# Two-layer graph network: score products of head pairs on the row halves, and a new task order in the attention loop

## What was changed

On PE, the scores of the two heads of a pair are issued together, one row tile at a time, with the matmuls of the two heads alternating; each head reads its own 64 of the 128 rows. The tiles of a pair are spread over two iterations. The score banks now rotate over four banks, and the query projections use bank 0 alone (the first bank 7). The filler work of an iteration is cut in two parts, and the second half of the first output row tile moves behind the loop. On DVE the normalisation of head h moves from the end of iteration h to the start of iteration h+1, behind the weight split and the query eviction, and the order inside an iteration becomes score, (output remainder), probability remainder, for each of three tiles. On ACT it becomes probability copy, (output copy), exponential, for each of three tiles.

```diff
--- before.py
+++ after.py
@@ -61,6 +61,23 @@
 FT_ORDER = [6, 7, 0, 1, 2, 3, 4, 5]
 
 BQ, BK, BV, BIQ, BIK, RMSW = range(6)
+
+
+def evac_bank(g):
+
+    if g == Q2_:
+        return 7
+    return 0 if Q2_ < g < O0 else evac_number(g) % 2
+
+
+def score_bank(h, r):
+
+    free = [1, 2, 3, 4]
+    for p in range(h // 2 + 1):
+        a0, b0, a1, b1 = free
+        banks = ((a0, a1, a0), (b0, b1, a1))
+        free = [b0, b1, a0, a1]
+    return banks[h % 2][r]
 
 
 def evac_number(g):
@@ -508,7 +525,7 @@
 
                 n = evac_number(g)
                 eng.wait_ge(proj_done, n + 1)
-                eng.activation(dst, bank[n % 2][:, 0:N], ACT.Identity, bias=bias).then_inc(evac_hi, 1)
+                eng.activation(dst, bank[evac_bank(g)][:, 0:N], ACT.Identity, bias=bias).then_inc(evac_hi, 1)
 
             def count_same(j):
 
@@ -582,18 +599,13 @@
                                bias=neg_max[:, h, r:r + 1], accum_out=row_sum[:, h, r:r + 1]).then_inc(exp_done, 1)
 
             for h in range(H0 + 1):
-                if h >= 2:
-                    out_hi(h - 2)
-                if h >= 1:
-                    prob_hi(h - 1, 0)
-                    prob_hi(h - 1, 1)
-                if h < H0:
-                    exponential(h, 0)
-                if h >= 1:
-                    prob_hi(h - 1, 2)
-                if h < H0:
-                    exponential(h, 1)
-                    exponential(h, 2)
+                for i in range(NT):
+                    if h >= 1:
+                        prob_hi(h - 1, i)
+                    if h >= 2 and i == 0:
+                        out_hi(h - 2)
+                    if h < H0:
+                        exponential(h, i)
                 if (t := tile_ahead(h)) is not None:
                     evac(Q2_ + t, q2_hi[:, t % 2, :], colv[:, BIQ, t:t + 1])
                 if (g := chunk_ahead(h)) is not None:
@@ -724,7 +736,7 @@
 
                 n = evac_number(g)
                 eng.wait_ge(evac_hi, n + 1)
-                eng.scalar_tensor_tensor(out=dst, in0=bank[n % 2][:, 0:N], scalar=bias, in1=hi.bitcast(F32),
+                eng.scalar_tensor_tensor(out=dst, in0=bank[evac_bank(g)][:, 0:N], scalar=bias, in1=hi.bitcast(F32),
                                          op0=ALU.add, op1=ALU.subtract).then_inc(evac_lo, 1)
 
             def dedupe(j):
@@ -857,31 +869,29 @@
 
             def score(h, r):
 
-                eng.wait_ge(qk_done, NT * h + r + 1)
-                eng.tensor_tensor_reduce(s_buf[:, h % 2, r, :], bank[2 + r][:, 0:N], mask[:, r, :], -SCALE0,
+                eng.wait_ge(qk_done, 2 * NT * (h // 2) + 2 * r + h % 2 + 1)
+                eng.tensor_tensor_reduce(s_buf[:, h % 2, r, :], bank[score_bank(h, r)][:, 0:N], mask[:, r, :], -SCALE0,
                                          -FAR, ALU.add, ALU.min, neg_max[:, h, r:r + 1]).then_inc(s_ready, 1)
 
+            def normalise(h):
+
+                eng.wait_ge(exp_done, NT * (h + 1))
+                link(eng.reciprocal(inv_sum[:, h, :], row_sum[:, h, :]))
+                for r in range(NT):
+                    ins = eng.tensor_scalar(s_buf[:, h % 2, r, :], s_buf[:, h % 2, r, :], inv_sum[:, h, r:r + 1],
+                                            None, ALU.mult)
+                ins.then_inc(p_ready, 1)
+
             for h in range(H0 + 1):
-                if h >= 2:
-                    out_lo(h - 2)
                 if h >= 1:
-                    prob_lo(h - 1, 0)
-                if h < H0:
-                    score(h, 0)
-                if h >= 1:
-                    prob_lo(h - 1, 1)
-                if h < H0:
-                    score(h, 1)
-                    score(h, 2)
-                if h >= 1:
-                    prob_lo(h - 1, 2)
-                if h < H0:
-                    eng.wait_ge(exp_done, NT * (h + 1))
-                    link(eng.reciprocal(inv_sum[:, h, :], row_sum[:, h, :]))
-                    for r in range(NT):
-                        ins = eng.tensor_scalar(s_buf[:, h % 2, r, :], s_buf[:, h % 2, r, :], inv_sum[:, h, r:r + 1],
-                                                None, ALU.mult)
-                    ins.then_inc(p_ready, 1)
+                    normalise(h - 1)
+                for i in range(NT):
+                    if h < H0:
+                        score(h, i)
+                    if h >= 2 and i == 0:
+                        out_lo(h - 2)
+                    if h >= 1:
+                        prob_lo(h - 1, i)
                 if (t := tile_ahead(h)) is not None:
                     evac(Q2_ + t, q2_lo[:, t % 2, :], q2_hi[:, t % 2, :], colv[:, BIQ, t:t + 1])
                 if (g := chunk_ahead(h)) is not None:
@@ -1076,17 +1086,17 @@
             def free_bank(g):
                 n = evac_number(g)
                 if n >= 2:
-                    eng.wait_ge(evac_lo, n - 1)
+                    eng.wait_ge(evac_lo, n - 1 if g < Q2_ + 2 else n)
 
             def project(g, src, kts, inputs_evac=None):
 
-                b = bank[evac_number(g) % 2][:, 0:N]
+                b = bank[evac_bank(g)][:, 0:N]
                 for kt in kts:
                     if inputs_evac is not None:
                         eng.wait_ge(evac_lo, inputs_evac + kt + 1)
                     mm = product(b, chunk(g, slice(kt * P, kt * P + P)), (src[0][:, kt, :], src[1][:, kt, :]),
                                  kt == 0, kt == FT - 1)
-                if kts[-1] == FT - 1:
+                if kts and kts[-1] == FT - 1:
                     mm.then_inc(proj_done, 1)
 
             def keyrows(j):
@@ -1147,26 +1157,29 @@
                 wait_chunk(g)
                 free_bank(g)
                 project(g, (xT_hi, xT_lo), every)
+            eng.wait_ge(idx_ready, EG)
             wait_chunk(Q2_)
-            free_bank(Q2_)
             project(Q2_, (a_hi, a_lo), every, evac_number(Q0))
             eng.wait_ge(v2_lo_ready, 6)
-            eng.wait_ge(idx_ready, EG)
 
             wait_chunk(Q2_ + 1)
             free_bank(Q2_ + 1)
             project(Q2_ + 1, (a_hi, a_lo), every[:3])
 
-            def scores(h):
-
-                t = h // 2
-                eng.wait_ge(evac_lo, evac_number(Q2_) + t + 1)
-                for r in range(NT):
-                    if h >= 1:
-                        eng.wait_ge(s_ready, NT * (h - 1) + r + 1)
-                    q = (q2_hi[rows(h), t % 2, r * P:r * P + P], q2_lo[rows(h), t % 2, r * P:r * P + P])
-                    product(bank[2 + r][:, 0:N], q, (k2_hi[rows(h), t, :], k2_lo[rows(h), t, :]), True, True) \
-                        .then_inc(qk_done, 1)
+            def scores(t, r):
+
+                used = [(6 * t - 2, 6 * t - 1), (6 * t - 3, 6 * t), (6 * t + 1, 6 * t + 2)][r]
+                if max(used) > 0:
+                    eng.wait_ge(s_ready, max(used))
+                if r == 0:
+                    eng.wait_ge(evac_lo, evac_number(Q2_) + t + 1)
+                n = slice(r * P, r * P + P)
+                for i, (q, k) in enumerate(((q2_hi, k2_hi), (q2_hi, k2_lo), (q2_lo, k2_hi))):
+                    for h in (2 * t, 2 * t + 1):
+                        mm = eng.matmul(bank[score_bank(h, r)][:, 0:N], q[rows(h), t % 2, n], k[rows(h), t, :],
+                                        start=(i == 0), stop=(i == 2))
+                        if i == 2:
+                            mm.then_inc(qk_done, 1)
 
             def turn(k, i):
 
@@ -1197,39 +1210,51 @@
                     mm = product(bank[2 * r + c], a, chunk(O0 + kt, slice(512 * c, 512 * c + 512)), kt == 0, kt == FT - 1)
                 return mm
 
+            def filler(h, part):
+
+                if h == 0:
+                    project(Q2_ + 1, (a_hi, a_lo), every[3:] if part == 0 else [])
+                elif h < H0 - 3:
+                    t = (h + 3) // 2
+                    if h % 2 == 1 and part == 0:
+                        wait_chunk(Q2_ + t)
+                        free_bank(Q2_ + t)
+                    first = 4 * ((h + 1) % 2) + 2 * part
+                    project(Q2_ + t, (a_hi, a_lo), every[first:first + 2])
+                elif h < H0 and part == 0:
+                    kt = h - (H0 - 3)
+                    wait_chunk(O0 + kt)
+                    if kt == 0:
+                        eng.wait_ge(evac_lo, evac_number(Q2_ + FT - 1) + 1)
+                    output_part(kt, 0, [0])
+                elif h == H0 - 1:
+                    wait_chunk(O0 + 3)
+                    output_part(3, 0, [0])
+                elif h == H0:
+                    for kt in range(2 * part, 2 * part + 2):
+                        output_part(kt, 1)
+
+            scores(0, 0)
+            scores(0, 1)
             for h in range(H0 + 1):
                 if h >= 1:
                     turn(h - 1, 0)
                     turn(h - 1, 1)
-                if h < H0:
-                    scores(h)
-                else:
-                    output_part(0, 1)
+                    filler(h, 0)
+                ahead = (h + 1) // 2
```

(30 more changed lines are left out.)

## The program it belongs to

```
def _L0_gnn_ref(x, edge_index, edge_type, edge_type_weights, wq, bq, wk, bk, wv, bv, wiq, biq, wik, bik, wiv, biv, wo, bo):
    N, OUT_F, H, D = 384, 1024, 16, 64
    q = x @ wq.T + bq
    k = x @ wk.T + bk
    v = x @ wv.T + bv
    q2 = (q @ wiq.T + biq).reshape(N, H, D).transpose(1, 0, 2)
    k2 = (k @ wik.T + bik).reshape(N, H, D).transpose(1, 0, 2)
    v2 = (v @ wiv.T + biv).reshape(N, H, D).transpose(1, 0, 2)
    mask = _build_mask(edge_index, edge_type, edge_type_weights, x.dtype)
    scale = 1.0 / np.sqrt(D).astype(np.float32)
    scores = jnp.einsum('hnd,hmd->hnm', q2, k2) * scale + mask[None]
    attn = jax.nn.softmax(scores, axis=-1)
    out = jnp.einsum('hnm,hmd->hnd', attn, v2)
    out = out.transpose(1, 0, 2).reshape(N, OUT_F)
    return out @ wo.T + bo
...
    x = _layernorm(x + _L0_gnn_ref(...), axis=-1)
    x = _layernorm(x + _L1_gnn_ref(x, edge_index, ...), axis=-1)
    return x
```

## The kernel as it stood

| | |
|---|---|
| median of 3 runs | 505.97 us (504.15 to 510.65) |
| the profiled execution, its time | 507.72 us |
| the profiled execution, its span | 505.8 us |
| PE busy | 437.9 us (87%) |
| DVE busy | 365.1 us (72%) |
| ACT busy | 256.9 us (51%) |
| POOL busy | 218.4 us (43%) |
| mean granted PE clock | 0.945 of full |
| chain that ended last | PE 73%, DVE 13%, ACT 5%, DMA 3% |

### One profiled run, no edit

How to read it: one execution, slowest core, us unless ns; L and a number is a source line. 1 busy time by engine, 2 the same in 40 slices (tenths; PEclk the granted TensorE clock), 3 DMA queues, 4 the chain that set the end, 5 groups by cost and what they waited for, 6 DMA issues and landing times.

```text
span 505.8 us, 7511 instructions
## 1 busy us (share of the span) xinstructions
PE 437.9 (87%) x2604; PEld 410.2 (81%) x2604; DVE 365.1 (72%) x773; ACT 256.9 (51%) x568; POOL 218.4 (43%) x187
## 2 busy tenths in 40 slices
PE   4999999999999988999999999988799999400394
PEld 3899888999999987899999988868699999400383
DVE  4798687786444488688888885677678778748757
ACT  4554444554333333576666664406466666406842
POOL 7120135474432297777787831000066666710000
PEclk9999999999999999799999999999899999855598
DMA  8899963235434466333433342791000000063003
GB/s 277 286 256 245 416 219 118 92 125 167 126 126 126 125 211 129 52 43 44 43 42 44 42 137 83 250 409 50 0 3 2 1 1 2 1 236 138 1 1 124
DMA packets 26047, 60.58 MB, mean 120 GB/s; under 512 B 12832, under 2 KB 13856, under 8 KB 25504
## 3 DMA queue, kind: packets, MB, share of 16 engines
q1 hardware_dynamic: 14160, 55.29, 32.9%
q0 software_dynamic: 11856, 4.89, 7.5%
HBM read 50.76 MB, written 9.40 MB: 119 GB/s over the span
## 4 chain that ended last, share of the span: by engine, by line
PE 73%; DVE 13%; ACT 5%; DMA 3%; issue 2%; POOL 2%; SPq 1%; DVEq 0%; POOLq 0%; ACTq 0%
PE psum L1064 18%; PE psum L1066 18%; PE psum L1065 18%; PE psum L1276 7%; PE psum L1277 7%; DVE w_lo L720 3%; PE psum L1179 3%; PE psum L1100 2%; DMA w_raw<-in_w_stream 2%; POOL tab_score L493 2%; ACT p L667 1%; PE psum L1306 1%; DMA sc<-tab_score 1%; DVE m L1000 1%; DVE stats L902 1%
## 5 line engine op out<-in xcount | busy, mean ns | idle before, releaser
L456 POOL DMA_INDIRECT tab_mask<-wedge,idx x51 | 54.8, 1075 | 98.3 <-DMA tab_mask<-wedge,idx 81.2
L476 POOL DMA_INDIRECT tab_count<-same,idx x51 | 83.7, 1641 | 23.1 <-DMA tab_count<-same,idx 12.9
L720 DVE TENSOR_TENSOR w_lo<-w_raw,w_hi 128x1024 fp32r<-128x1024 f32 x55 | 74.2, 1351 | 21.4 <-ACT w_hi L505 20.2
L1064 PE MATMUL psum<-xT_hi,w_hi 128*128 128x384 f32 x192 | 66.8, 348 | 10.3 <-DVE w_lo L761 6.6
L1276 PE MATMUL psum<-lr_hi,onehot 128*128 128x260 f32 x306 | 74.0, 285 | 0.0
L1277 PE MATMUL psum<-lr_lo,onehot 128*128 128x260 f32 x306 | 74.0, 284 | 0.0
L1065 PE MATMUL psum<-xT_lo,w_hi 128*128 128x384 f32 x192 | 65.5, 341 | 0.0
L1066 PE MATMUL psum<-xT_hi,w_lo 128*128 128x384 f32 x192 | 65.4, 341 | 0.0
L505 ACT ACTIVATE w_hi<-w_raw 128x1024 fp32r<-128x1024 f32 x55 | 57.7, 1051 | 10.9 <-DMA w_raw<-in_w_stream 8.0
L493 POOL DMA_INDIRECT tab_score<-score_e,idx x51 | 52.0, 1019 | 23.4 <-DVE score_e L973 11.4
L1276 PEld LDWEIGHTS psum<-lr_hi,onehot 128*128 128x128 f32 x306 | 58.4, 191 | 0.0
(11 more groups left out here) (202 smaller groups left out, 1080.9 us busy)
## 6 DMA issues: line engine op xcount, KB each, us to landing
w_raw<-in_w_stream SPq DMA_DIRECT2D x60, 512.0 KB, 3.5
tab_score<-far SPq DMA_DIRECT2D x2, 2304.0 KB, 15.7
src_row<-in_srcL SPq DMA_DIRECT2D x1, 3264.0 KB, 13.4
dst_row<-in_dstL SPq DMA_DIRECT2D x1, 3264.0 KB, 19.9
sc<-tab_score SPq DMA_DIRECT2D x4, 768.0 KB, 9.3
xT_raw<-in_xT SPq DMA_DIRECT2D x4, 384.0 KB, 4.9
xn<-in_x SPq DMA_DIRECT2D x1, 1536.0 KB, 16.5
sc<-tab_score SPq DMA_DIRECT2D x4, 384.0 KB, 4.4
```

Of the source, the lines that this page charges most:

```text
L456: eng.indirect_dma_start(tab_mask[i], bass.IndirectOffsetOnAxis(ap=idx0[:, t:t + 1].bitcast(U32), axis=0), wedge[:, t:t + 1], None).then_i ...
L476: eng.indirect_dma_start(tab_count[t % 2], bass.IndirectOffsetOnAxis(ap=idx1[:, t:t + 1].bitcast(U32), axis=0), same[:, t:t + 1], None, co ...
L720: eng.tensor_tensor(w_slot(w_lo, wo_lo, down_lo, g), w_raw[:, g % RAW, :], w_slot(w_hi, wo_hi, down_hi, g).bitcast(F32), ALU.subtract).the ...
L1064: eng.matmul(dst, a[0], b[0], start=start, stop=False)
```

## Timing with the edit

The kernel now needs 7.5% more time.

The changed kernel takes 544.17 us (median of 4 runs, 543.07 to 549.94) against 507.9 us (median of 4 runs, 504.15 to 510.65): a ratio of 1.0748, 95% interval 1.0699 to 1.0797. The profiled execution took 544.22 us, its span is 542.4 us (before: 507.72 and 505.8).

What follows compares the result with a forecast made beforehand. PE limited the loop before; the change closes a longer ring through the engines. Seven odd and six even heads take about 112 us where 85 were, taken as 20 to 27 us more: 529 us, range 514 to 542.

Steps and rivals of the forecast that it cites:

- long ring of waits: Sixteen-head loop: normalisation behind weight split or query eviction closes a ring through the engines, about 9.3 us odd, 7.8 even heads.
- the sum outside thirteen regular iterations: Loop start and end: four half output parts moved behind the loop cost some 2.5 us; the start gains about as much.
- The terms listed: Durations along one head's ring, first transposes to normalisation; even heads swap in six projection matmuls (1.0) and query eviction (1.2).
- One base: Loop before the change: seven odd and six even heads took 85 us, against about 112 us after.
- an allowance: Loop: some hand-overs between engines overlap, so the loss was taken as 20 to 27 us.
- The gain on TensorE: Score products in the loop: two heads side by side on row halves remove half of nine steps, about 0.76 us a head.
- The strongest way to the other side: Loop: engines run ahead, DVE's 5.7 to 5.9 us a head sets the pace, 497 us; faster by over 2%: chance 0.06.

## Afterwards

### Why the prediction was wrong in its size

**The direction and the main mechanism held.** The forecast was slower by about 23 us, to 529 us (514 to 542), because the moved normalisation closes a long ring of waits through all three engines. The change made it slower by 36 us, to 544.2 us. The main cause of the measured outcome is that VectorE now normalises a head behind two pieces of side work in its queue: the weight split (ScalarE's rounded copy of a weight chunk, then VectorE's remainder) and the query eviction (the same two steps for a projected query tile). Both wait for ScalarE's half, done only after the third exponential, and the transposes of the next iteration wait for the normalisation. Moving only this block in the kernel before, with nothing else of the change, gave 541.3 us (ratio 1.073, 1.064 to 1.081); putting only this block back in the changed kernel gave 519.0 us (ratio 1.028, 1.020 to 1.037). The two do not add up to the change; each kernel has its own longest ring, and the granted clock differed from run to run.

**The step that failed is the sum outside thirteen regular iterations, put at zero.** It said that the output parts moved behind the loop cost 2.5 us, that the start of the loop gains about as much, and it counted the ring only up to head 13. The start lost instead. The first normalisation also stands behind a query eviction and a weight split now, and starts 8.3 us after the first score product where it was 4.0: +4.4 us. The last two heads took 15.0 us where they had taken 12.5: +2.5. Both are the moved normalisation's doing in the main: with that block alone put back the two stretches took 4.2 and 12.9 us. From the last reciprocal to the last residual addition it is +3.3, of which the moved output parts explain some 1.8: five other runs with the same TensorE work at that place took 34.7 us at full clock, where the kernel before took 32.9, and the profiled execution of the change took 36.2 with the clock at 0.95. The other 3.0 us lie ahead of the loop (1.4) and behind layer 0 (1.6). They are within what unchanged code varies by: five other kernels with the same code ahead of the loop reached the first score product at 199.9 to 204.0 us (the change at 201.4, the kernel before at 200.0), and the work behind layer 0 took 168 to 171 in the profiles of all eight kernels. Together this is 13 us, about all that the forecast was short of.

**The ring was sized rightly for odd heads; for even heads its length was near, its path was not.** Forecast were 9.3 us for an odd head and 7.8 for an even one; the timeline shows 9.1 to 9.3 and 7.6 to 7.8. The terms listed add up to 9.2 to 9.7 and to 7.3 to 7.8, so one sum was taken at the low end and the other at the high end. In even heads the forecast went from the second score through the next score products and six projection matmuls to the query eviction. The trace goes from the probability remainder through the third transposes (0.55 us), the score products (0.76), the third score (0.55) and its exponential (0.71) to that eviction, and no projection is in it. That the even heads came out right is in part luck. The thirteen iterations from the first to the fourteenth reciprocal were put at 112 us and took 111.7.

**One base was too low, and an allowance made up for it by luck.** The thirteen iterations of before were taken as 85 us, thirteen times the steady 6.56. The first of them took 9.8 us, at a granted clock of 0.81, so they took 88.3 and the loop lost 23.4 us, not 27. The forecast had lowered its 27 us to 20 to 27 for hand-overs that overlap. The trace shows nothing of that kind, since the iterations took the full sum; the two errors cancelled, and neither explains the miss.

**The gain on TensorE is real and buys nothing here.** Half of nine score steps were to fall away in each head. The trace shows the two heads' matmuls starting in the same instant, six in three steps of 0.17 us, so that a head's nine steps (1.56 us) fill 0.78. The Trainium skill, in the page "TensorE: Matmul & The Clock Gate", section "Why this matters for your kernels", says that matmuls whose operands lie in distinct row groups run concurrently, with starts at most 4 ns apart; the starts here agree, as they are equal to 0.01 us. But TensorE is idle for 25 of 101.7 us in the loop of the changed kernel, and even with the normalisation put back and the output copy one tile later, when the loop is back at 6.62 us a head, it is idle for 6 of 79.5 us. The Trainium skill's page "TensorEngine Tiling (Array Packing)", section "PSUM Bottleneck", warns that tiling speeds TensorE up but not the evacuation of PSUM. The traces agree as far as VectorE's work goes: it was busy for 67.1 us of those twelve iterations before and for 68.0 in that last kernel. It was not the busiest engine there, as TensorE had 73.3 of the 79.5 us.

**A second, shorter ring makes up most of the rest.** With the normalisation back where it was, 2.8% remained. TensorE's next score products wait for a bank that the running head's second score frees, and this score stood behind the copy and the remainder of the finished output. Moving those two one tile later brought 519.0 us to 513.9 (ratio 1.011, 1.003 to 1.019) and the loop from 7.23 to 6.62 us a head. So the rotation of the banks is not the main cause, but it has a price: with VectorE's and ScalarE's old orders and TensorE's new one the kernel took 524.5 us, and TensorE stood still for 13.4 us in twelve heads until the score that frees the bank was done. The alternation by tile is not at fault, since the kernel that keeps it and has the normalisation put back, at 519.0 us, is no slower than that one without it. What makes up the last 1.1% was not tested. In that kernel's profile the loop accounts for 1.1 us of it and the moved output parts for some 1.8.

**The strongest way to the other side did not come.** It was that the engines would run ahead of each other and VectorE's 5.7 to 5.9 us a head set the pace, 497 us. A ring that returns to the same queue once a head leaves no room to run ahead.

### What to carry to other kernels

Before a task is moved in an engine's queue, list what now stands ahead of it and what each of those waits for: a task at the head of the chain (here the normalisation that releases the transposes) must not stand behind side work that waits for another engine's side work. Walk the ring once round, from a task back to itself an iteration later, and add up durations: here that gave 9.3 and 7.8 us where 9.1 to 9.3 and 7.6 to 7.8 were measured. Where the ring can close over more than one path, add up each, as the sum for even heads followed a path that was not the longest. Then do the same walk for the first and the last iterations: a sum that ended at the loop's regular heads missed 6.9 of 36 us there.

### What the runs showed of the hardware

- Matmuls on the two row halves ran side by side even when three of one head and then three of the other were issued: six in 0.73 us with the time to the next instruction, as against 0.71 when issued in turn, and 544.3 against 544.2 us for the kernel. The trace records the fourth as starting with the first. The Trainium skill ("TensorE: Matmul & The Clock Gate", part 3, section "The mechanism") says that matmuls start and end strictly in program order; the record of this run differs from it, and whether the engine or the last stage of building reordered them was not tried.
- Idle time on TensorE did not by itself bring a lower clock. The changed kernel's loop had TensorE idle for 25 of 101.7 us at a mean granted clock of 0.99. With only the normalisation moved, one even head ran at a granted clock of 0.69 (a mean over parts at 1.2 and parts at 2.4 GHz) and took 11.05 us, where the other even heads at full clock took 7.7 to 8.0. Ahead of it TensorE had been idle for 1.7 of 16.3 us at full clock. What brought the clock down in that head was not tested. TensorE's steps of 384 columns are 0.32 us apart at the lower level and 0.17 at the upper, as the kernel before shows at the start of its loop (granted clock 0.50 from 202.5 to 207.4 us) and behind it.
